# Convolution with a channel's inputs as weights, in four column groups, and its result turned on TensorE

### What does this kernel compute?

```
x = x + own_attention(paged_attention(x))     # two attention stages
u_m = x * (arange(512) < length[b])     # x: (B=32, S=32, L=512), one kernel per channel s
y[b, s, i] = sum_{j <= i} kernel[s, i - j] * u_m[b, s, j] + D[s] * u_m[b, s, i]
y = y * (arange(512) < length[b])
x = x + y @ W_base.T + b_base + lora(router(y), y)
```

### What does the change do?

The masked inputs of one channel, 128 partitions by 32 columns, become the weight, and the Toeplitz matrix streams past it, in pieces of 512, 384, 256 and 128 columns. Four channels run at a time in the four groups of 32 columns and write to 32 partitions each of one bank. VectorE masks the bank, four turns on TensorE bring it back to the feature-major layout, and ScalarE copies it to `y_t`. The tokens of `y_t` now stand in the order (s, b); to match, `x` is stored to `x_dram` tile by tile in `attend_own` and loaded back in the new order in `convolve`, and each tile of the output goes out in four transfers of 64 KB instead of one of 256 KB. The copies of `base_high` move to the same ScalarE stream, with no other change.

```diff
--- before.py
+++ after.py
@@ -144,6 +144,7 @@
         m.k_dram = scratch("k_dram", [2, B, D, HALF * S])
         m.v_dram = scratch("v_dram", [2, B, HALF, S, D])
         m.lag_dram = scratch("lag_dram", [S, L + P])
+        m.x_dram = scratch("x_dram", [TILES, P, DM])
 
 
         m.qb = sbuf("qb", [P, 2 * HQ * S])
@@ -1254,6 +1255,7 @@
     out_ready, x_ready = sem("out_ready4"), sem("x_ready")
     masked = sem("um_masked")
     um_turned, um_copied = sem("um_turned"), sem("um_copied")
+    m.x_stored = sem("x_stored")
     PARTS = 16 * 4
 
     BLOCKS_V, BLOCKS_P, BLOCKS_A = range(0, 4), range(4, 6), range(6, 8)
@@ -1267,9 +1269,18 @@
             sp.dma_start(m.lag_dram[:, 0:L].rearrange("s (a b) -> a s b", a=SA), lags[0:SA, :].rearrange("p (s b) -> p s b", s=S)).then_inc(lag_out, 16)
             sp.dma_start(m.lag_dram[:, L:L + P], zero[0:S, :]).then_inc(lag_out, 16)
             sp.wait_ge(lag_out, 32)
+            def store_x(tile):
+                sp.wait_ge(masked, tile + 1 + LEAD)
+                for b in range(BPT):
+                    sp.dma_start(m.x_dram[:, :, :].rearrange("t (g b) n -> (t g) b n", b=B)[:, tile * BPT + b, :], m.x[b * S:(b + 1) * S, tile, :]).then_inc(m.x_stored, 16)
+
+            for tile in range(TILES - 2):
+                store_x(tile)
             sp.wait_ge(made, 3 * TILES + LEAD)
             for i in range(TOEP):
                 toeplitz(sp, m, i, i)
+            for tile in range(TILES - 2, TILES):
+                store_x(tile)
 
         @block.gpsimd
         def _(pool):
@@ -1596,10 +1607,10 @@
 
 
     sem = m.sem
-    RING = 8
-    rev = m.wk[:, 0:KT]
-    mask = m.wk[:, 128:128 + KT * B].rearrange("p (k b) -> p k b", k=KT)
-    rev_in = sem("rev_in")
+    OUTS = 4
+    lens_i = m.wk[:, 0:1].bitcast(I32)
+    from_column = m.wk[:, 1:2]
+    y_rows = m.wk[:, 128:128 + 2 * DM].rearrange("p (j n) -> p j n", j=2)
 
     o = m.own_from
     raw = m.big[:, o:o + KT * DM]; o += KT * DM
@@ -1608,28 +1619,26 @@
     m.b_base = m.big[:, o:o + DM]; o += DM
     m.b_router = m.big[:, o:o + EXP]
     m.ffn_in = sem("ffn_in")
+    m.x_back = sem("x_back")
+    lens_in = sem("lens_in5")
     weights_in, high_ready, low_ready = sem("ffn_weights_in"), sem("ffn_high_ready"), sem("ffn_low_ready")
-    convolved, copied, order = sem("convolved"), sem("conv_copied"), sem("vector_order5")
+    convolved, order = sem("convolved"), sem("vector_order5")
+    rows_masked, rows_turned, rows_copied = sem("rows_masked"), sem("rows_turned"), sem("rows_copied")
     u_t = m.um_t.rearrange("p k (s b) -> p k s b", b=B)
-    y_t = m.y_t.rearrange("p k (b s) -> p k b s", b=B)
 
     with nc.Block() as block:
         @block.sync
         def _(sp):
-            sp.dma_start(rev, t["consts"][:, C_REV:C_REV + KT]).then_inc(rev_in, 16)
+            for g in range(BPT):
+                sp.dma_start(lens_i[g * B:(g + 1) * B, :], bass.AP(t["lens2"].tensor, 0, [[1, B], [1, 1]])).then_inc(lens_in, 16)
             sp.dma_start(raw, t["w_base"].rearrange("p k n -> p (k n)")).then_inc(weights_in, 16)
+            sp.wait_ge(m.x_stored, 16 * TILES * BPT)
+            sp.dma_start(m.x, m.x_dram.rearrange("t p n -> p t n")).then_inc(m.x_back, 16)
             for dst, src in ((m.w_rl, t["w_rl"]), (m.lora_b, t["lora_b"]), (m.b_base, row_of(t["b_base"], DM)), (m.b_router, row_of(t["b_router"], EXP))):
                 sp.dma_start(dst, src).then_inc(m.ffn_in, 16)
             for i in range(S - TOEP):
-                sp.wait_ge(convolved, i + 1)
+                sp.wait_ge(convolved, i // BPT + 1)
                 toeplitz(sp, m, TOEP + i, i)
-
-        @block.scalar
-        def _(act):
-            act.wait_ge(weights_in, 16)
-            for piece in range(KT):
-                cols = slice(piece * DM, (piece + 1) * DM)
-                nc.scalar.activation(exact(m.base_high[:, cols]), raw[:, cols], ACT.Copy).then_inc(high_ready, 1)
 
         @block.gpsimd
         def _(pool):
@@ -1641,36 +1650,58 @@
 
         @block.tensor
         def _(pe):
-            with pe.Fori(0, S // TOEP) as it:
-                for group in range(TOEP // RING):
-                    for d in range(KT):
-                        for i in range(RING):
-                            slot = group * RING + i
-                            s = TOEP * it + slot
-                            if d == 0:
-                                pe.wait_ge(m.toep_in[slot], 16 * it + 16)
-                                pe.wait_ge(copied, s + 1 - RING + LEAD)
-
-                            ins = nc.tensor.matmul(bank(m, i)[:, d * B:KT * B], m.toep[:, slot, L - (d + 1) * P:L - d * P],
-                                                   u_t[:, 0:KT - d, bass.ds(s, 1), :].rearrange("p k o b -> p k (o b)"),
-                                                   start=(d == 0), stop=(d == KT - 1), skip_group_check=True)
-                            if d == KT - 1:
-                                ins.then_inc(convolved, 1)
+            def products(q):
+                if q >= OUTS:
+                    pe.wait_ge(rows_masked, q - OUTS + 1)
+                for g in range(BPT):
+                    s = BPT * q + g
+                    pe.wait_ge(m.toep_in[s % TOEP], 16 * (s // TOEP) + 16)
+                for k in range(KT):
+                    for g in range(BPT):
+                        s = BPT * q + g
+                        ins = nc.tensor.matmul(bank(m, q % OUTS)[g * B:(g + 1) * B, 0:L - k * P], u_t[:, k, s, :], m.toep[:, s % TOEP, k * P:L],
+                                               start=(k == 0), stop=(k == KT - 1), skip_group_check=True)
+                ins.then_inc(convolved, 1)
+
+            def turn_rows(q):
+                pe.wait_ge(rows_masked, q + 1)
+                if q >= 2:
+                    pe.wait_ge(rows_copied, q - 1)
+                for k in range(KT):
+                    ins = nc.tensor.transpose(bank(m, OUTS + q % 2)[:, k * P:(k + 1) * P], y_rows[:, q % 2, (KT - 1 - k) * P:(KT - k) * P], m.ident)
+                ins.then_inc(rows_turned, 1)
+
+            for q in range(TILES):
+                products(q)
+                if q >= 1:
+                    turn_rows(q - 1)
+            turn_rows(TILES - 1)
 
         @block.vector
         def _(dve):
-            dve.sem_inc(copied, LEAD)
             link = link_on(dve, order)
-            dve.wait_ge(rev_in, 16)
-
-            link(nc.vector.tensor_tensor(mask, rev.unsqueeze(2).broadcast_to([P, KT, B]), m.lens2.unsqueeze(1).broadcast_to([P, KT, B]), ALU.is_lt))
-            with dve.Fori(0, S // RING) as it:
-                for i in range(RING):
-                    s = RING * it + i
-                    dve.wait_ge(convolved, s + 1)
-                    nc.vector.tensor_tensor(y_t[:, :, :, bass.ds(s, 1)].rearrange("p k b o -> p k (b o)"),
-                                            bank(m, i)[:, 0:KT * B].rearrange("p (k b) -> p k b", k=KT), mask, ALU.mult).then_inc(copied, 1)
-            dve.wait_ge(copied, S + LEAD)
+            dve.wait_ge(lens_in, 16 * BPT)
+            link(nc.vector.tensor_scalar(from_column, lens_i, -1.0, float(L), ALU.mult, ALU.add))
+            for q in range(TILES):
+                dve.wait_ge(convolved, q + 1)
+                if q >= 2:
+                    dve.wait_ge(rows_turned, q - 1)
+                nc.vector.scalar_tensor_tensor(y_rows[:, q % 2, :], m.keys, from_column, bank(m, q % OUTS), ALU.is_ge, ALU.mult).then_inc(rows_masked, 1)
+            dve.wait_ge(rows_masked, TILES)
+
+        @block.scalar
+        def _(act):
+            def copy_rows(q):
+                act.wait_ge(rows_turned, q + 1)
+                nc.scalar.activation(m.y_t[:, :, q * P:(q + 1) * P], bank(m, OUTS + q % 2).rearrange("p (k n) -> p k n", k=KT), ACT.Copy).then_inc(rows_copied, 1)
+
+            act.wait_ge(weights_in, 16)
+            for piece in range(KT):
+                cols = slice(piece * DM, (piece + 1) * DM)
+                nc.scalar.activation(exact(m.base_high[:, cols]), raw[:, cols], ACT.Copy).then_inc(high_ready, 1)
+            for q in range(TILES):
+                copy_rows(q)
+            act.wait_ge(rows_copied, TILES)
 
 
 def feed_forward(nc, t, m):
@@ -1788,6 +1819,7 @@
             tt, ts = nc.vector.tensor_tensor, nc.vector.tensor_scalar
             link = link_on(dve, order)
             dve.wait_ge(m.ffn_in, 16 * 4)
+            dve.wait_ge(m.x_back, 16)
             def route_weights(tile, j):
                 dve.wait_ge(routed, tile + 1 + LEAD)
                 z, w = logits[:, j, :], weights[:, j, :]
@@ -1811,7 +1843,7 @@
                 row = m.x[:, bass.ds(tile, 1), :].rearrange("p o n -> p (o n)")
                 link(tt(rest[:, j, :], row, m.b_base, ALU.add))
                 dve.wait_ge(summed, tile + 1 + LEAD)
-                dve.wait_ge(out_done[j], 16 * it + 16)
+                dve.wait_ge(out_done[j], 16 * BPT * it + 16 * BPT)
```

(9 more changed lines are left out.)

### What does the profiler show before the change?

One profiled execution on the slowest core, in us unless ns is written; L12 is line 12 of the kernel. 1 busy time (PEld: TensorE's weight loads), 2 busy tenths in 40 slices (PEclk: granted clock), 3 DMA queues, 4 the chain that ended last, 5 costly groups with the idle time before them and its releaser, 6 DMA issues. The chain is left out here.

```text
span 1474.9 us, 30397 instructions
## 1 busy us (share of the span) xinstructions
PE 1370.4 (93%) x8272; PEld 1116.8 (76%) x8272; DVE 951.4 (65%) x2582; ACT 818.4 (55%) x2122; POOL 734.9 (50%) x946
## 2 busy tenths in 40 slices
PE   5999999989999999999999999998989988999698
PEld 4878888867788788878788877887878864666496
DVE  2687888866666666666666666666980018888427
ACT  3488999975555555555555555555422324555312
POOL 2087677774554545555454555544856642122022
PEclk9999999989999999999999999999999999999899
DMA  8554343356777877877787787774111150000341
GB/s 194 138 138 131 107 142 112 117 148 195 222 226 232 244 228 220 252 220 225 232 242 231 221 253 223 223 232 121 51 36 50 50 200 3 0 0 0 118 161 57
DMA packets 246169, 228.40 MB, mean 155 GB/s; under 512 B 28944, under 2 KB 209328, under 8 KB 244336
## 3 DMA queue, kind: packets, MB, share of 16 engines
q1 hardware_dynamic: 216080, 134.70, 31.5%
q0 software_dynamic: 30048, 93.20, 20.9%
HBM read 200.45 MB, written 27.34 MB: 154 GB/s over the span
## 5 line engine op out<-in xcount | busy, mean ns | idle before, releaser
L861 DVE CUSTOM_DVE_ANT_0 wk<-psum,wk 128x544 f32<-128x544 f32 x256 | 185.5, 725 | 208.2 <-PE psum L773 192.1
L249 POOL DMA_INDIRECT gathered_values<-in_v,idx_now x256 | 259.8, 1015 | 109.5 <-issue 58.3
L892 ACT ACTIVATE wk<-psum 128x512 f32<-128x512 f32 x256 | 152.9, 597 | 259.7 <-PE psum L779 259.7
L793 PE MATMUL psum<-wk,gathered_values 128*128 128x128 f32 x2048 | 270.7, 276 | 1.3 <-ACT wk L892 1.3
L793 PEld LDWEIGHTS psum<-wk,gathered_values 128*128 128x128 f32 x2048 | 248.9, 192 | 1.7 <-ACT wk L892 1.7
L419 POOL TENSOR_SCALAR roped<-raw,wk 128x128 f32<-128x128 f32 x320 | 185.1, 595 | 121.6 <-DVE raw L596 121.2
L886 ACT ACTIVATE wk<-wk,small 128x544 f32<-128x544 f32 x256 | 191.7, 749 | 31.2 <-DVE small L865 7.8
L772 PE MATMUL psum<-gathered_keys,qb 128*128 128x288 f32 x512 | 171.2, 416 | 39.7 <-DMA gathered_keys<-in_kT 37.0
L628 PE MATMUL psum<-w_high,x_high 128*128 128x512 f32 x384 | 159.0, 414 | 15.9 <-DVE w_low L540 10.4
L779 PE MATMUL psum<-ident,wk 128*128 128x128 f32 x1024 | 155.2, 274 | 0.4 <-DVE wk L841 0.2
L773 PE MATMUL psum<-gathered_keys,qb 128*128 128x256 f32 x512 | 153.7, 382 | 0.0
(11 more groups left out here) (254 smaller groups left out, 2544.7 us busy)
## 6 DMA issues: line engine op xcount, KB each, us to landing
gathered_keys<-in_kT SPq DMA_DIRECT2D x1024, 64.0 KB
q_dram<-stage_q SPq DMA_DIRECT2D x64, 256.0 KB, 2.3
qb<-q_dram POOLq DMA_DIRECT2D x32, 512.0 KB, 5.6
gathered_values<-in_w SPq DMA_DIRECT2D x11, 1024.0 KB, 5.5
wo_raw<-in_wo SPq DMA_DIRECT2D x32, 256.0 KB, 2.6
big<-lag_dram SPq DMA_DIRECT2D x32, 256.0 KB, 5.7
v_dram<-stage_v SPq DMA_DIRECT2D x64, 64.0 KB, 1.9
k_dram<-stage_q SPq DMA_DIRECT2D x16, 256.0 KB, 2.3
```

Source lines behind the costliest of these rows:

```text
L249: pool.indirect_dma_start(out=value_block(m, half, k), out_offset=None, in_=t["v"].rearrange("a g k n -> (a g k) n"), in_offset=bass.Indir ...
L793: ins = nc.tensor.matmul(out_bank(j // HALF)[:, r * P:(r + 1) * P], value_block(m, slot, k)[:, r * D:(r + 1) * D], probs_t[:, j % 2, k * P ...
L861: nc.vector.tensor_tensor_reduce(out=masked[:, j % 2, :], in0=scores_bank(j), in1=mask[:, j // HK, :], scale=1.0, scalar=-3.0e38, op0=ALU. ...
L892: nc.scalar.activation(probs_t[:, j % 2, :], turned_bank(), ACT.Copy).then_inc(p_copied, 1)
```

### How fast was the old version?

| | us |
|---|---|
| median of 3 runs | 1482.19 (1476.61 to 1482.72) |
| the profiled execution, its own time | 1476.57 |
| its span | 1474.9 |
| the convolution's first matmul begins | 1399.48 |
| its last mask on VectorE ends (1427.35 + 1.92) | 1429.27 |
| the feed-forward's first matmul begins | 1430.86 |
| last residual addition on VectorE ends (1471.52 + 0.69) | 1472.21 |
| Toeplitz matrix, issue to landing, median | 5.7 |
| W_base (1024 KB), issue to landing | 5.0 |

### Faster or slower?

About level: a run takes 0.36% more time than it did.

| | before | after |
|---|---|---|
| median us, 12 runs each | 1477.39 (1471.85 to 1482.72) | 1484.29 (1477.53 to 1487.6) |
| ratio after/before | | 1.0036, 95% interval 1.0019 to 1.0054 |
| profiled execution, us; its span | 1476.57; 1474.9 | 1482.64; 1480.9 |

The change makes the kernel slower by 0.36%, some 5 us; the two medians alone lie 6.9 us (0.47%) apart, which is inside the interval. The two profiled executions differ by 6.0 us of span; cut at events that both have, it splits as follows (us from the span's start, differences in us).

The account below looks back on a forecast made before the run. The prediction took TensorE to bound the convolution before and the transfers after. About 2 us lost there and about 1 us at the output were summed to about +2.5 us, giving 1484.5 us, range 1477 to 1492.

Parts of the forecast that it names:

- The price of one new tile: Convolution on TensorE: 5,120 columns at 0.47 ns, 2.4 us of products for four channels, plus 0.66 us to turn them.
- The saving of eight: Convolution: eight tiles take 24.6 us, then mask 0.75 and copy 0.60; by TensorE alone some 3 us won.
- The wait of about 5 us: Convolution, fifth tile: wanted 12 us in, its matrices land some 17 us in, so TensorE waits about 5 us.
- The rate it took: Convolution's transfers: 8.1 MB, with the reload of x, at about 300 GB/s take 27 us.
- The transfers as the limit up to the last tile: Convolution: last tile starts near 27 to 28 us, stage ends near 32 against 29.8 before, 2 us lost.
- The stores of x: Storing x for the new order: said to lie off the path, with no time added.
- the slower branch: Convolution: the 5 us wait halves the clock, two tiles at double length, 1491 us; slower by over 0.5% given 0.18.
- The end: Output behind the last result: four smaller transfers a tile add about 1 us.
- terms of 2 and 1: 2 us lost in the convolution and about 1 us for the split output transfers, given as about +2.5 us.
- The other side of the forecast: Convolution: transfers asked for four at a time run at 350 to 400 GB/s, no wait, TensorE's saving remains: 1479 us.

### Why was the forecast right in direction and short in size?

**The main cause.** The new token order needs x reloaded (2.1 MB), and the reload stands ahead of the second sixteen Toeplitz matrices. The convolution goes through eight tiles of four channels, and the fifth is the first to need them: TensorE waits 4.87 us, and the tile after the wait runs at half clock, 4.42 us instead of 2.36. With the reload alone moved behind the matrices the kernel took 1478.62 us, ratio 1.0003 (0.9980 to 1.0026) to the kernel before instead of 1.0036, and the convolution 28.76 us instead of 35.56.

**The price of one new tile: right. The saving of eight: too small.** The forecast took 2.4 us for the products of four channels from the score products in column groups; 2.36 was measured, and 0.66, 0.75 and 0.60 us for turn, mask and copy came out as read. But it added the turn to the products, 24.6 us for eight tiles or 3.1 each, and the tiles followed each other at 2.88. It said that TensorE alone would save some 3 us, where its own terms (24.6, 0.75 and 0.60 against 29.8) give 3.8. With the new form alone (no round trip of x, one output transfer per tile) the convolution took 28.06 us against 31.37 before, 3.3 less, and the kernel 0.9980 (0.9959 to 1.0001) of the time before. That the number meets the forecast is luck, as 2.7 us of waits for matrices are in it. From first product to last copy this kernel took 26.75 us, so an estimate without the waits is 24.1 against 29.8, or 5.7 saved.

The Trainium skill's page "TensorEngine Tiling (Array Packing)", section "When to Use Tiling", names this swap: when the streamed side is 32 wide, make it the weight and run four column tiles. The page's table "Theoretical Speedup" allows up to four times, and the trace comes near it: here a full-width product of 512 columns takes 0.88 us (7.03 us for eight), or 1.72 ns a column, and the column groups take 2.36 us for 5,120, or 0.46 ns: 3.7 times.

**The wait of about 5 us: right, with both of its ends too early.** The forecast had the matrices 17 us in and TensorE ready at 12; measured from the first product they came at 18.5 and TensorE was ready at 13.6, so the wait was 4.87 us. The rate it took, about 300 GB/s, held for the whole way: from the issue of W_base (1400.50) to the fifth tile (1417.56) 17.1 us passed for the 5.0 MB that had to land, 293 GB/s on average, though the windows in the wait stood at 369 to 389. Data came only 1 to 2 us behind the issue, and part of the 5.7 MB that had moved by then belonged to later matrices. But the transfers began later: W_base was issued 1.45 us behind the first product, behind four tiny loads of lengths that took 1.72 us to issue, and before the change 0.13 us ahead of it. On the other side the first two tiles ran at half clock, 7.29 us for both instead of 4.51. The wait hid that: with them at full clock the fifth tile began 20.15 us behind the start of the last copy, against 20.19. That the two delays nearly cancel is luck.

**The transfers as the limit up to the last tile: wrong.** The forecast had the last tile start 27 to 28 us in because all 8.1 MB had to land first. All matrices had landed by 1424, and tiles six to eight followed at TensorE's own 2.88 us. The last tile started 29.2 us in; without the half clock of the fifth it would have been 27.1. The forecast's place was near, by another path than the one it gave.

**The stores of x: not off the path.** The forecast put them at nothing. TensorE began 1.08 us behind the last `um_t` copy with them (1.08 or 1.09 in four executions with the new products) and 0.56 without: the last four are issued until 0.38 us behind that copy, and the next stage waits for it. That is 0.5 us.

**The step that failed in size: the clock, left out of the sum.** The forecast named it only as the slower branch, at 1491 us with two tiles at double length; two times 2.4 us on top of 1484.5 are 1489.3. It belonged to the likeliest case, and one tile paid for it, 2.06 us. When the wait was filled with 7.03 us of other matmuls the granted clock stayed at full and the tile took 2.36 us; with 4.46 us of filling TensorE still stood for 3.31 us, and the tile took 4.05. These are single executions; the convolution took 33.43 us with the full filling against 35.56. So the stage lost 4.2 us where 2 were forecast: 2.06 of it by the clock, 0.5 by the stores of x.

The Trainium skill's page "TensorE: Matmul & The Clock Gate", section "HAM oscillation — how this bites in real kernels", describes this chain in a kernel of its own: a wait for a transfer, the clock gate closing to half, the next stretch slow. By that section the trace agrees: PEclk 1.00, then 0.74 and 0.50 in the wait, and a fifth tile at 4.42 us.

**The end: right.** Four transfers per output tile instead of one were to cost 1 us; the stretch behind the last addition grew from 2.69 to 3.86 us, and was 2.67 with one transfer.

**Not forecast: 1.4 us in the feed-forward.** They go with the clock. This stage starts each time behind a pause of TensorE, and the granted clock falls to half shortly before or after its first product (1430.86 before, 1434.30 in the change). In the seven profiled executions the clock was back at full 3.6, 4.9, 6.2, 6.2, 7.6, 7.9 and 8.0 us behind the stage's first product, and the stage took 41.56, 42.12, 42.71, 42.66, 43.34, 43.50 and 43.51 us. The 4.9 is the kernel before, the 8.0 the change, the 3.6 the new form alone; the two at 6.2 have the new token order too. These windows are of the kernel before and of the change; the third number from the right is the granted clock:

```profile
1434.00:1436.00 2.00, 2.00 (x7) 1.57 (x6) 1.65 (x9) 0.00 (x0) 0.00 (x0) 0.56 0.00 0
```
```profile
1440.00:1442.00 2.00, 2.00 (x7) 1.50 (x6) 0.00 (x0) 0.00 (x0) 0.00 (x0) 0.50 0.00 0
1442.00:1444.00 2.00, 2.00 (x11) 1.51 (x11) 0.76 (x5) 1.31 (x3) 0.40 (x1) 0.93 0.00 0
```

Whether the change moves that moment or chance does is not shown.

**The sum.** Forecast +2.5 us, from terms of 2 and 1; measured a ratio of 1.0036, +5.3 us, with an interval of +2.8 to +8.0. The median of 1484.29 lies close to the forecast 1484.5 only because the twelve runs of before have a lower median, 1477.39, than the three that the forecast started from, 1482.19; that is luck. The other side of the forecast, transfers at 350 to 400 GB/s that make the wait vanish, came true in its rate and not in its effect. Handling the order alone, with the old products, gave 1.0047 (1.0020 to 1.0073): as far as these runs tell, the order costs more than the new form saves. And with the reload moved the change only draws level: what the convolution saves, 2.6 us, is spent on the split output transfers (1.2) and on the feed-forward's half clock (1.2).

### What carries over to other kernels?

When an engine is made faster, ask when its next operands land, and put nothing else on the queue ahead of them: a reload that only the next stage needs belongs behind the transfers that TensorE waits for. Price a wait on TensorE of several us with the half-clock stretch behind it, and look whether an earlier slow stretch is hidden in the wait, since speeding that one up gains nothing. A change of token order is paid for by everything that must follow it; cost the round trip and the split output transfers as their own terms.

### What did the runs show of the hardware?

- The granted clock can fall while TensorE's records leave no gap. With the old products it went to half at about 1432.6, with records back to back since 1428 (windows at 2.00 busy of 2.00), and stayed there until about 1436. In the kernel before, it fell at about 1428.9, 0.3 us behind the last product. What started either is open. Ahead of the convolution, too, the same pauses (1.57 and 1.72 us around a turn of 0.66) left the clock at full in three executions with the new products and stood beside a fall to half at about 1397.9 in the change's own.
- Waits of 2.30 us (new form alone) and 2.47 us (reload moved) left the clock at full. In the wait of 4.87 us it fell about 2.3 us in, and behind a wait of 3.31 us it fell 0.4 us after TensorE had gone back to work. One execution each.
- Transfers of 256 KB with rows of 2 KB, with the reload of x behind them, held 383 to 402 GB/s in the windows from 1412 to 1426 with the reload moved; in the kernel before, between 1410 and 1420, it was 299 GB/s at a share of 1.00. A share of 1.00 was not the ceiling of the rate.
- The issue of a transfer takes the queue's engine time of its own, which did not follow the size: 0.43 us each for four loads of 128 bytes and 0.42 us for W_base of 1 MB. For a Toeplitz matrix it was 0.43 us in the median before and 0.58 in the change, up to 1.45.
- In the change part of the spread between runs goes with the clock: the four runs of the change with a mean granted clock of 0.981 took 1477.5 to 1482.8 us, the four with 0.973 or 0.974 took 1482.6 to 1487.6. With the reload moved the twelve runs show no such relation.
- The last `um_t` copy ended between 1398.0 and 1405.4 us in the seven profiled executions, with the same work ahead of it but for the stores of x. A difference of a few us is better read stage by stage than from the spans.
